# Two chained attention blocks: the key row t as a TensorE product over 512 channels instead of a VectorE sum

**Profiler page.** One profiled execution on the slowest core, in us unless ns is written; L12 is line 12 of the kernel. 1 busy time (PEld: TensorE's weight loads), 2 busy tenths in 40 slices (PEclk: granted clock), 3 DMA queues, 4 the chain that ended last, 5 costly groups with the idle time before them and its releaser, 6 DMA issues.

```text
span 3376.1 us, 43116 instructions
## 1 busy us (share of the span) xinstructions
PE 3318.1 (98%) x17064; PEld 2507.6 (74%) x17064; DVE 2084.1 (62%) x2952; ACT 1503.3 (45%) x2363; POOL 608.3 (18%) x411
## 2 busy tenths in 40 slices
PE   8999999999999999999999999999999999999989
PEld 6766887768876688666887678776787667877668
DVE  4577447774577735776367763677536775377653
ACT  1555226552265523654236631466325662256521
POOL 0224002330023300323002320033201331012300
PEclk8999999999999999999999999999999999999999
DMA  9233123240232303323033230322203222132111
GB/s 341 53 82 103 48 65 108 60 138 13 82 100 79 110 16 103 76 82 119 7 116 82 70 110 13 113 82 69 107 16 114 77 69 106 41 100 63 29 50 32
DMA packets 97686, 273.77 MB, mean 81 GB/s; under 512 B 28880, under 2 KB 39376, under 8 KB 87248
## 3 DMA queue, kind: packets, MB, share of 16 engines
q1 hardware_dynamic: 97488, 271.02, 25.7%
HBM read 205.68 MB, written 29.66 MB: 70 GB/s over the span
## 4 chain that ended last, share of the span: by engine, by line
PE 88%; DVE 6%; issue 3%; ACT 2%; DMA 1%; POOL 0%; POOLq 0%; SPq 0%; DVEq 0%; ACTq 0%
PE ops L605 20%; PE sps L649 13%; PE sps L685 13%; PE tps L695 13%; PE ops L710 13%; PE sps L605 8%; PE tps L605 3%; PE sps L619 2%; DVE nmax L1185 2%; PE sps L750 2%; ACT pr L923 1%; PE sps L591 1%; DVE pt L1199 1%; PE tps L584 1%; DVE xa L1288 1%
## 5 line engine op out<-in xcount | busy, mean ns | idle before, releaser
L923 ACT ACTIVATE pr<-sps,nmax 128x1024 f32<-128x1024 f32 x576 | 642.9, 1116 | 613.8 <-DVE nmax L1185 315.0
L1185 DVE TENSOR_REDUCE nmax<-sps 128x1 f32<-128x1024 f32 x512 | 624.3, 1221 | 143.7 <-PE sps L685 137.6
L695 PE MATMUL tps<-idn,pr 128*128 128x128 f32 x4608 | 604.8, 273 | 15.6 <-DVE p_even L1191 4.5
L695 PEld LDWEIGHTS tps<-idn,pr 128*128 128x128 f32 x4608 | 536.0, 140 | 107.8 <-issue 16.0
L1468 POOL TENSOR_TENSOR kq<-osum,rb 64x512 fp32r<-64x512 f32 x64 | 98.1, 1533 | 1965.0 <-DVE osum L1215 1965.0
L605 PE MATMUL sps<-kq,xn 128*128 128x512 f32 x1536 | 362.7, 392 | 0.0
L605 PE MATMUL ops<-xn,wqk 128*128 128x512 f32 x1152 | 334.7, 413 | 1.2 <-DMA wqk<-wqk_split 1.2
L605 PEld LDWEIGHTS sps<-kq,xn 128*128 128x128 f32 x1536 | 284.8, 188 | 57.3
L685 PE MATMUL sps<-kb,qb 128*128 128x512 f32 x1024 | 288.7, 403 | 0.0
L685 PE MATMUL sps<-kq 128*128 128x512 f32 x1024 | 282.3, 399 | 2.9 <-ACT pr L923 1.7
L605 PE MATMUL ops<-pt,v 128*128 128x256 f32 (+1 forms) x1536 | 271.4, 337 | 0.0
(11 more groups left out here) (139 smaller groups left out, 4190.4 us busy)
## 6 DMA issues: line engine op xcount, KB each, us to landing
rb<-inverse_sums SPq DMA_DIRECT2D x144, 256.0 KB, 4.0
pt<-m_split SPq DMA_DIRECT2D x16, 2048.0 KB, 10.0
wqk<-wqk_split SPq DMA_DIRECT2D x31, 1024.0 KB, 6.7
kq<-kq SPq DMA_DIRECT2D x64, 256.0 KB, 4.0
y<-in_x SPq DMA_DIRECT2D x8, 2048.0 KB, 8.2
kb<-kb SPq DMA_DIRECT2D x64, 256.0 KB, 3.8
out_x<-y SPq DMA_DIRECT2D x64, 256.0 KB, 2.1
wp<-wp_split SPq DMA_DIRECT2D x30, 512.0 KB, 4.1
```

Of the source, the lines that this page charges most:

```text
L695: last = nc.tensor.transpose(tps[h][:, j * P:(j + 1) * P], pr[:, i % 2, (4 * h + j) * P:(4 * h + j + 1) * P], idn[:])
L923: nc.scalar.activation(pr[:, i % 2, :], sps[unit[0]][:], ACT.Exp, bias=nmax[:, i % 4:i % 4 + 1], accum_out=rsum[:, i // GRP % 2, i % GRP:i ...
L1185: op.tensor_reduce(out=nmax[:, i % 4:i % 4 + 1], in_=src[:], axis=AX.X, op=ALU.max, negate=True).then_inc(maxed, 1)
```

**Starting point.**

- median of three runs: 3378.25 us (3377.97 to 3382.61)
- the profiled execution's own time: 3377.97 us
- its span: 3376.1 us
- mean granted TensorE clock: 0.995 of full speed
- TensorE busy with matmuls: 3318.1 us, 98% of the span
- TensorE weight loads (beside the matmuls): 2507.6 us, 74%
- VectorE busy: 2084.1 us, 62%
- ScalarE busy: 1503.3 us, 45%
- GpSimd busy: 608.3 us, 18%
- the chain of work that ended last: PE 88%, DVE 6%, issue 3%, ACT 2%, DMA 1%

**Computes.**

```python
hn = group_norm(x, gn_gamma, gn_beta)              # (8, 512, 32*32)
q = conv1x1(hn, q_w, q_b).reshape(b, c, h * w)
k = conv1x1(hn, k_w, k_b).reshape(b, c, h * w)
v = conv1x1(hn, v_w, v_b).reshape(b, c, h * w)
scores = jnp.einsum('bci,bcj->bij', q, k) * scale
attn = jax.nn.softmax(scores, axis=-1)
out = jnp.einsum('bcj,bij->bci', v, attn)
out = conv1x1(out, proj_w, proj_b)
return x + out
```

**Change tried.**

`key_row`, its buffers (`t_row`, `ones_r`, `t_add`, two rows of `gs`) and its semaphore go. Once, in the prologue, VectorE builds `tw`: the vector w of 512 channels, repeated over 128 columns, as a high and a low part (four operations each, of 128x128). For each image and half, TensorE multiplies `tw` by `xn` with the three-part product `split_mm` over four channel tiles, 12 matmuls, which gives the row on all 128 partitions.

```diff
@@ -67,7 +67,6 @@
 E_BATCH = E_Q0 + 2
 GN_STEPS = NH * KT + 4
 GN_FIRST, GN_NEXT, GN_OWN = range(3)
-T_STEPS = KT + 4
 A_PRO, A_BATCH = KT, 3 * KT
 U_STAT = BLK + 1
 U_MEAN = 2 * BLK + 2
@@ -190,7 +189,6 @@
         v32 = at("v32", [P, MT, C], 0)
         v = at("v", [P, MT, 2 * C], KT * N, F32R)
         qb = at("qb", [P, 4, N], KT * N, F32R)
-        t_row = at("t_row", [P, 2, N], KT * N, F32R)
         w1_raw = at("w1_raw", [P, KT, 2 * C], KT * N)
         wv_place = at("wv_place", [P, 2 * KT * C], 2 * KT * N, F32R)
         p_odd = at("p_odd", [P, MT, HALF], 2 * KT * N)
@@ -210,8 +208,7 @@
         wqk = sb("wqk", [P, 2, KT, 2 * P], F32R)
         wp = sb("wp", [P, 2, 2, C], F32R)
         trow = sb("trow", [P, N])
-        ones_r = sb("ones_r", [P, P], F32R)
-        t_add = sb("t_add", [P, 1])
+        tw = sb("tw", [P, 2, KT, P], F32R)
         otmp = sb("otmp", [P, HALF])
         osum = sb("osum", [P, HALF])
         idn = sb("idn", [P, P])
@@ -223,7 +220,7 @@
         t0 = sb("t0", [P, 1])
         bst = sb("bst", [P, KT, NH, 6])
         mv = sb("mv", [P, KT, 2])
-        gs = sb("gs", [P, 12, KT])
+        gs = sb("gs", [P, 10, KT])
         expo = sb("expo", [P, KT])
         nmax = sb("nmax", [P, 4])
         rmax = sb("rmax", [P, 4])
@@ -287,7 +284,6 @@
         gn_coef = sem("gn_coef")
         gn_val = sem("gn_val")
         gn_next = sem("gn_next")
-        t_sum = sem("t_sum")
         next_lo = sem("next_lo")
         gn_hi = sem("gn_hi")
         gn_lo = sem("gn_lo")
@@ -769,9 +765,9 @@
             pe.wait_ge(w_in[M2], 32)
             pe.wait_ge(w_lo[M1], KT)
             product(wv1_raw, wp1_raw)
-            pe.wait_ge(p_vec, 7)
+            pe.wait_ge(p_vec, 6 + 2 * KT)
             by_vector(tps[0][:, 0:KT], wp1_raw, BV1).then_inc(p_mm, 1)
-            pe.wait_ge(p_vec, 8)
+            pe.wait_ge(p_vec, 7 + 2 * KT)
             pe.wait_ge(wqk_in, 32)
             channel_unit(pro_unit(0), wqk, P, 0)
             channel_unit(pro_unit(1), wqk, 0)
@@ -824,10 +820,7 @@
                     channel_unit(s_unit(b, S_K1 + c), wbig[0], c * P)
                 for h in range(NH):
                     pe.wait_ge(t_free[h], b * T_BATCH + (T_ROW + 1))
-                    pe.wait_ge(t_sum, (b + 1) * T_STEPS)
-                    for l in range(2):
-                        last = mm(tps[h][:], ones_r[:], t_row[:, l, h * HALF:(h + 1) * HALF], start=l == 0, stop=l == 1)
-                    last.then_inc(t_ready[h], 1)
+                    split_mm(tps[h][:], cut(tw, 0, P), cut(xn, h * HALF, (h + 1) * HALF)).then_inc(t_ready[h], 1)
                 v_units([s_unit(b, S_V1 + n) for n in range(MT // 2)], wbig[1])
 
                 def scores1(i):
@@ -1089,7 +1082,14 @@
                 op.tensor_scalar(der[:, KB1, :], tps[0][:, 0:KT], SCALE1, None, ALU.mult).then_inc(p_vec, 1)
                 op.tensor_scalar(der[:, TWC, :], tps[0][:, KT:2 * KT], SCALE1, None, ALU.mult).then_inc(p_vec, 1)
                 op.tensor_scalar(t0[:], tps[0][:, 2 * KT:2 * KT + 1], SCALE1, None, ALU.mult).then_inc(p_vec, 1)
-                op.tensor_copy(ones_r[:], ones[:]).then_inc(p_vec, 1)
+                dve.wait_ge(p_vec, 5)
+                for k in range(KT):
+                    op.tensor_scalar(tw[:, 0, k, :], ones[:], der[:, TWC, k:k + 1], None, ALU.mult).then_inc(p_vec, 1)
+                dve.wait_ge(p_vec, 5 + KT)
+                for k in range(KT):
+                    op.scalar_tensor_tensor(out=tw[:, 1, k, :], in0=ones[:], scalar=der[:, TWC, k:k + 1],
+                                            in1=tw[:, 0, k, :].bitcast(F32), op0=ALU.mult,
+                                            op1=ALU.subtract).then_inc(p_vec, 1)
 
             def filled(unit):
                 dve.wait_ge(s_ready[unit[0]], unit[1] + 1)
@@ -1251,24 +1251,6 @@
                 dve.wait_ge(s_free[unit[0]], unit[1] + 2)
                 for c in range(2):
                     gn_stats(y, 2 * j + c, h)
-
-            def key_row(b):
-
-                done = b * T_STEPS
-                a, c = scale_of(GN_OWN)
-                op.tensor_tensor(gs[:, 10, :], gs[:, a, :], der[:, TWC, :], ALU.mult).then_inc(t_sum, 1)
-                op.tensor_tensor_reduce(out=gs[:, 11, :], in0=gs[:, c, :], in1=der[:, TWC, :], scale=1.0, scalar=0.0,
-                                        op0=ALU.mult, op1=ALU.add, accum_out=t_add[:]).then_inc(t_sum, 1)
-                dve.wait_ge(t_sum, done + 2)
-                op.tensor_scalar(trow[:], y[:, 0, :], gs[:, 10, 0:1], t_add[:], ALU.mult, ALU.add).then_inc(t_sum, 1)
-                for k in range(1, KT):
-                    dve.wait_ge(t_sum, done + 2 + k)
-                    op.scalar_tensor_tensor(out=trow[:], in0=y[:, k, :], scalar=gs[:, 10, k:k + 1], in1=trow[:],
-                                            op0=ALU.mult, op1=ALU.add).then_inc(t_sum, 1)
-                dve.wait_ge(t_sum, done + 2 + KT)
-                op.tensor_scalar(t_row[:, 0, :], trow[:], 1.0, None, ALU.mult).then_inc(t_sum, 1)
-                dve.wait_ge(t_sum, done + 3 + KT)
-                op.tensor_tensor(t_row[:, 1, :], trow[:], t_row[:, 0, :].bitcast(F32), ALU.subtract).then_inc(t_sum, 1)
 
             def next_norm(b, u):
 
@@ -1342,7 +1324,7 @@
             gn_variance(0, 0, EPS0)
             dve.wait_ge(p_mm, KT + 2)
             op.tensor_tensor(der[:, BO0, :], tps[1][:, 0:KT], vec[:, BP0, :], ALU.add).then_inc(p_vec, 1)
-            dve.wait_ge(p_vec, 7)
+            dve.wait_ge(p_vec, 6 + 2 * KT)
             for n in (WQ0, WK0, WP0):
                 dve.wait_ge(w_lo[n], KT)
             dve.wait_ge(wv_in, 16)
@@ -1366,7 +1348,6 @@
                 gn_coefficients(b, GN_OWN, G1, BE1)
                 for k in range(0, KT, 2):
                     gn_apply_pair(b, GN_OWN, y, k)
-                key_row(b)
                 for c in range(KT):
                     unit = s_unit(b, S_K1 + c)
                     src = filled(unit)
```

**After the run.** The kernel now needs 1.2% more time.

The changed kernel took 3422.11 us (median of 4 runs, 3420.34 to 3423.39), the kernel before 3380.43 us beside it (4 runs, 3377.97 to 3385.02). The ratio is 1.012, 95% interval 1.0104 to 1.0136: slower by 41.7 us where 35.3 were forecast, and outside the range of 3409 to 3418 us. Of the 8.6 us between the forecast of 3413.5 us and the measured median, 2.2 us stand already in the kernel before (3380.43 us here, 3378.25 us in the forecast), and 6.4 us in the difference. The profiled execution took 3420.28 us, its span is 3418.4 us.

The account below looks back on a forecast made before the run. The prediction took TensorE to bound the stage: 3378.25 us before, plus 36.3 us for the added matmuls, minus about 1 us for lighter VectorE work, nothing for the prologue, gave 3413.5 us, range 3409 to 3418 us.

Parts of the forecast that it names:

- the price of a matmul: Key-row stage on TensorE: one 512-column matmul costs 0.227 us, so 20 more per image cost 4.53 us, 36.3 for eight.
- the work taken from VectorE: Row stage: about 7 us less VectorE work per image, hardly on the path, so about 1 us off in all.
- the eight new operations in the prologue: Prologue on VectorE: eight 128x128 operations, some 2 us, fit into 2.54 us of idle time, so nothing is added.
- Sum: 3378.25 + 36.3 - 1: Whole kernel: time before, plus added matmuls, minus VectorE relief, gives 3413.5 us, 1.04% slower, range 3409 to 3418 us.
- The term put at nothing: Prologue: the new VectorE operations fit where VectorE waits for TensorE, so nothing is added to the time.
- the forecast difference: Whole kernel: 36.3 us of added matmuls less about 1 us of VectorE relief, 35.3 us slower.

**Why the loss was foreseen and its size was outside the range.**

**The main cause is the 160 extra matmuls on the engine that sets the end.** The changed kernel computes the key row with 24 instead of 4 matmuls for each of eight images. In the chain of waits the row takes 5.44 us instead of 0.91, 4.53 x 8 = 36.2 us in all. With ten of the twelve matmuls of each half left out, the kernel was back at 3378.41 us, 0.9994 of the kernel before (0.9985 to 1.0002). With twenty matmuls for each image added to the otherwise untouched kernel before, the shortest period of an image rose from 411.43 to 415.98 us, 4.55 x 8 = 36.4 us.

**Right: the price of a matmul.** The prediction divided the time of a stretch of 96 matmuls by their number (0.227 us) and multiplied by 160. The added ones cost 0.227 us each, and their weight loads stayed hidden.

**Right: the work taken from VectorE gives almost nothing back.** The prediction read 2.60 us of idle time of VectorE behind the row and took off 1 us in all. The idle time grew to 9.56 us, and the shortest period of an image was 0.17 us below that of the kernel before when the matmuls were left out (411.26 against 411.43 us). That makes 1.4 us over eight images, an estimate; the stretch from the first key unit to the end was 0.3 to 0.9 us shorter. VectorE's busy time fell by 50 us: a large number on a page that is worth about 1 us.

**Right: the eight new operations in the prologue are free.** They took 2.0 us, where VectorE waited for TensorE. Added alone to the kernel before, they gave a ratio of 1.0003 (0.9994 to 1.0012).

**Wrong: the step "Sum: 3378.25 + 36.3 - 1" with a range of 4.5 us to either side.** The 36.3 us stood up; the base and the width of the range did not. The step took the median of three runs as the place where the kernel before stands, and let only the change move the time. But one program does not have one time here. The kernel before took 3378.31 to 3384.55 us over 21 runs, and the changed kernel was timed at 3422.11 us (4 runs) on one occasion and at 3416.28 us (4 runs, ratio 1.0106, 1.0089 to 1.0123) on another. The second lies inside the range, the first outside. The measured median lies 8.6 us above the sum: 2.2 us because the kernel before itself came out at 3380.43 us, and 6.4 us because the difference was 41.7 us and not 35.3. The term put at nothing is the prologue, whose length varies from one execution to the next: in the trace first read, the key units of the first image started at 358.87 us with the kernel before and at 365.71 with the changed one. Those 6.84 us looked like a cost of the change, but a second profile of each had it the other way round, 365.95 us before and 360.16 changed. One of the three runs given (3377.97 to 3382.61 us) already lay 4.4 us above their median, which the range of 4.5 us barely covers for the kernel before alone.

**What sets the early or late start is the granted clock of TensorE.** In the prologue it falls from 2.4 to 1.2 GHz in all four profiled executions of the two kernels, the first time while TensorE runs a series of 64 matmuls of 128x1 for the bias vectors. In three of the four it falls again, at or just behind the end of the last such series. In the early executions the mean granted clock from 45 to 55 us was 0.87 and 0.89 and from 65 to 75 us 1.00 and 0.87; in the late ones 0.63 and 0.64, then 0.66 and 0.66. The same 64 bias matmuls took 8.86 us in the early execution of the kernel before and 11.32 us in the late one of the changed kernel, and the 144 matmuls behind the last bias series 32.96 and 35.45 us. With three other pieces that are longer by 0.69, 0.82 and 0.51 us this comes to 7.0 us, where the key units begin 6.84 us later. From 9 to 75 us the mean granted clock was 0.87 in the first trace of the kernel before and 0.77 in both late executions: an estimate of 66 x 0.10 = 6.6 us. The runs go with it: with the eight new operations moved to a later place in the changed kernel, two runs at a mean clock of 0.995 took 3415.0 and 3415.6 us, two at 0.993 took 3422.0 and 3422.7. For the kernel before it was 3378.67 to 3380.99 us at 0.995 (6 runs) and 3383.82 to 3384.55 us at 0.993 (5 runs); the other 10, at 0.994, lie between 3378.31 and 3382.72 us. The Trainium skill, TensorE: Matmul & The Clock Gate, section "What's actually happening", says that the gate looks at TensorE's activity on a beat that does not restart with the kernel, so that the moment of a transition varies. The traces agree that it varies: the instructions are identical up to 40 us, and the first fall comes later in one execution (mean 0.77 from 25 to 35 us) than in the other (0.67). They differ in the size: the section gives half a microsecond to either side for the first rise, and these two means put the first falls 2 us apart (0.10 x 10 us / 0.5). That such a beat is behind it no run here shows, and what picks the case for one execution was not tried.

**Compared like with like, the forecast difference holds.** From the first key unit on, the changed kernel takes 35.5 to 36.1 us more. Over the whole span: of the executions that started early, 3412.9 - 3376.1 = 36.8 us, of which 1.3 us are a later first key unit (360.16 against 358.87 us); of those that started late, 3418.4 - 3382.5 = 35.9 us; 35.3 were forecast. A smaller part also varies with copies that land late: with twenty matmuls for each image added to the kernel before, the first period took 419.30 us instead of 415.98, with 2.3 us of waits for two DMA copies. The excess of the first timing is in part the luck of the draw: three of the changed kernel's four runs had the low mean clock of 0.993 and the fourth 0.994, and the kernel before, in the four runs beside them, took 3377.97, 3378.25, 3382.61 and 3385.02 us. Why all four of the changed kernel lay above 3420 us stays open; at the later occasion its four ran from 3414.84 to 3419.84 us.

**What to carry to other kernels.**

Where one engine is busy 98% of the span and its chain shows no waits, its own work is priced straight: count the added instructions and multiply by the time of their neighbours, and put nearly nothing on the other side for an engine that already waits there. When a difference of some microseconds shows in the trace ahead of the first changed instruction, profile both kernels again before giving it a cause. A range must hold the spread of one program's own executions (here 7 us), not only the doubt about the change.

**What was not expected of the hardware.**

TensorE counts as busy without a gap in the prologue, and its granted clock still halves there, from some 28 to 52 us in the late execution: being busy with 128x1 matmuls and their weight loads did not keep the clock. Whether the clock falls again at the last such series is worth about 2.5 us: 0.66 against 1.00 from 65 to 75 us, and 35.45 against 32.96 us for the 144 matmuls there. In the loop over images the granted clock is 1.00, except in the last image, where TensorE waits for the group norm and no work of a next image fills the gap (0.50 from 3260 to 3270 us in the changed kernel). The shortest period of an image is the same to 0.02 us between two executions of one kernel (415.80 and 415.78, 411.43 and 411.41 us); within one execution other periods are up to 1.7 us longer.
